# Gate sums by a scan on VectorE, squares summed on ScalarE, and a second norm stored in runs

### What does this kernel compute?

```python
h = base_weight.T[ids] + lora_A[ids] @ lora_B
x = layernorm(h)
q, k, v = x @ Wq, x @ Wk, x @ Wv                              # 256, 256, 512 wide
g = log_sigmoid(x @ gk_w1 @ gk_w2 + gk_b2) / 16
b = cumsum(g within a chunk of 64 tokens)                     # per head and feature
A = causal((q * exp(b) / 8) @ (k * exp(-b)).T)                # within a chunk
o = (q * exp(b) / 8) @ H + A @ v                              # H: state carried from the chunk before
H = exp(b_last).T * H + (k * exp(b_last - b)).T @ v
o = o / sqrt(mean(o * o over the head's 128) + 1e-5) * g_norm_w
h = h + (o * silu(x @ Wg)) @ Wo
x2 = layernorm(h)
# expert e of 8 takes positions 16 e to 16 e + 15 of every sequence: 256 tokens
h = h + (silu(x2 @ w1[e]) * (x2 @ w3[e])) @ w2[e]             # 704 wide inside
```

### What does the change do?

Four things are changed. The running sums of the gates are no longer a matmul: the gates are made transposed (features on the partitions, tokens along the row), and a scan on VectorE adds along the row, starting anew where `keep` is 0. The first chunk is laid out backwards (the host turns ids, expert weights and output accordingly), so that both chunks count away from the border. ScalarE squares each head by itself, with the sum of the squares as a second output, and VectorE's reductions are gone. The remainder of expert 0's w2 chunk is made by GpSimd. The second norm is laid out so that a pair writes runs of 16 values (64 bytes) where it wrote single values 32 bytes apart; scratch is laid out by expert and stored with two transfers a pair. The order of VectorE's work between the two gated products is changed by it. Semaphores and constants that follow from this are left out below.

```diff
-        cum_w = sb("cum_w", [P, P])
+        keep = sb("keep", [P, 2 * KT * SCAN])
...
-        gk = sb("gk", [P, 2, D])
-        e_pos = sb("e_pos", [P, KT, PT])
-        e_neg = sb("e_neg", [P, KT, PT])
+        gk = sb("gk", [P, 2 * KT * SCAN])
+        run_sum = sb("run_sum", [P, 2 * KT * SCAN])
+        e_qk = sb("e_qk", [P, 2 * KT * 2, 2, CHUNK])
...
         def x2_view(x2, j):
-            return x2[:, :].rearrange("p (e kt i j) -> p kt e i j", e=E, kt=2 * KT, i=POS)[:, :, :, :, bass.ds(j, 1)].rearrange(
-                "p kt e i j -> p kt e (i j)")
+            return x2[:, :].rearrange("p (e j kt i) -> p kt e j i", e=E, kt=2 * KT, i=POS)[:, :, :, bass.ds(j, 1), :].rearrange(
+                "p kt e o i -> p kt e (o i)")
+        def x2_of(x2, e, k):
+            return x2[:, bass.ds(e * KT * ET, KT * ET)].rearrange("p (j k n) -> p k j n", k=KT, n=2 * POS)[:, k, :, :]
...
             def store_h2(j):
                 sp.wait_ge(h2_done, j + 1)
-                sp.dma_start(scratch[:, :, bass.ds(j, 1), :].rearrange("t p j d -> p t (j d)"),
-                             Hres[:, bass.ds(j * 2, 2), :]).then_inc(h2_stored, 16)
+                for t in range(2):
+                    sp.dma_start(scratch[:, bass.ds(j, 1), t, :, :].rearrange("e o i d -> e (o i) d"),
+                                 Hres[:, bass.ds(j * 2 + t, 1), :].rearrange("p o d -> p (o d)")).then_inc(h2_stored, 16)
             with sp.Fori(0, NP) as j:
                 store_h2(j)
-            sp.wait_ge(h2_stored, 16 * NP)
+            sp.wait_ge(h2_stored, 2 * 16 * NP)
             def load_residual(e, s):
-                sp.dma_start(h_res[:, s, :].rearrange("p (t d) -> p t d", t=2),
-                             scratch[:, bass.ds(e * POS, POS), :, :].rearrange("t i j d -> (i j) t d")
-                             ).then_inc(res_in[s], 16)
+                of_half = scratch[e, :, :, :, :] if isinstance(e, int) else scratch[bass.ds(e, 1), :, :, :, :].rearrange(
+                    "o j t i d -> (o j) t i d")
+                sp.dma_start(h_res[:, s, :].rearrange("p (h d) -> p h d", h=2),
+                             of_half.rearrange("(h j) t i d -> (j t i) h d", h=2)).then_inc(res_in[s], 16)
...
+            pool.wait_ge(consts, 8)
+            nc.gpsimd.memset(keep[:, :].rearrange("p (b h n) -> p (b h) n", h=2, n=CHUNK + 1)[:, :, 0:1], 0.0).then_inc(consts, 1)
...
+                rows = slice(0, rows2(c) if isinstance(c, int) else P)
+                cols = first2(c)
+                pool.wait_ge(w2_hi_done, c + 1)
+                nc.gpsimd.tensor_tensor(e_lo[rows, cols], raw[0][rows, cols], e_hi[rows, cols].bitcast(f32),
+                                        ALU.subtract).then_inc(w2_lo_done, 1)
...
             def square(j, t):
                 act.wait_ge(pv_done, 2 * j + t + 1)
                 need(act, ss_done, 2 * j + t)
-                nc.scalar.activation(sq[:, :], o_ps[t][:, :], ACT.Square).then_inc(sq_done, 1)
+                need(act, ms_done, 2 * j + t - 1)
+                for h in range(H):
+                    cols = slice(h * DV, (h + 1) * DV)
+                    last = nc.scalar.activation(sq[:, cols], o_ps[t][:, cols], ACT.Square, accum_out=ss[:, t, h:h + 1])
+                last.then_inc(ss_done, 1)
...
-                    act.wait_ge(cum_done, j + 1)
+                    act.wait_ge(scan_done, j + 1)
                     need(act, qg_done, j)
-                    nc.scalar.activation(e_pos[:, :, :].rearrange("p k n -> p (k n)"), cum_ps[:, :], ACT.Exp).then_inc(epos_done, 1)
                     need(act, kg_done, j)
-                    nc.scalar.activation(e_neg[:, :, :].rearrange("p k n -> p (k n)"), cum_ps[:, :], ACT.Exp, scale=-1.0).then_inc(eneg_done, 1)
+                    sums = run_sum[:, :].rearrange("p (b h n) -> p b h n", h=2, n=CHUNK + 1)[:, :, :, 0:CHUNK]
+                    factors = e_qk[:, :, :, :].rearrange("p (b h) w n -> p b (h w) n", h=2)
+                    nc.scalar.activation(factors[:, :, 1:3, :], sums, ACT.Exp, scale=1.0 / GATE_NORM).then_inc(epos_done, 1)
+                    nc.scalar.activation(factors[:, :, 0::3, :], sums, ACT.Exp, scale=-1.0 / GATE_NORM).then_inc(eneg_done, 1)
...
-            def sums(j, t):
-                dve.wait_ge(sq_done, 2 * j + t + 1)
-                need(dve, ms_done, 2 * j + t - 1)
-                nc.vector.tensor_reduce(ss[:, t, :], sq[:, :].rearrange("p (h n) -> p h n", h=H), AX.X,
-                                        ALU.add).then_inc(ss_done, 1)
...
             def log_sigmoid(j):
                 dve.wait_ge(ln_done, j + 1)
-                need(dve, cum_done, j)
-                nc.vector.scalar_tensor_tensor(gk[:, :, :].rearrange("p a b -> p (a b)"), z_ps[:, :], 0.0,
-                                               lsig[:, :], ALU.min, ALU.subtract).then_inc(gk_done, 1)
+                need(dve, scan_done, j)
+                nc.vector.scalar_tensor_tensor(gk[:, :].rearrange("p (b n) -> p b n", n=SCAN)[:, :, 1:1 + S],
+                                               z_ps[:, :].rearrange("p (b n) -> p b n", n=S), 0.0,
+                                               lsig[:, :].rearrange("p (b n) -> p b n", n=S),
+                                               ALU.min, ALU.subtract).then_inc(gk_done, 1)
+            def running_sums(j):
+                need(dve, eneg_done, j)
+                dve.wait_ge(consts, 9)
+                wait_apart(dve, gk_done, j + 1, dve_passed)
+                nc.vector.tensor_tensor_scan(run_sum[:, :], keep[:, :], gk[:, :], 0.0, ALU.mult, ALU.add).then_inc(scan_done, 1)
...
             def gated_qk(j):
+                def of_blocks(x):
+                    return x.rearrange("p (b n) -> p b n", n=CHUNK)
                 dve.wait_ge(epos_done, j + 1)
+                dve.wait_ge(eneg_done, j + 1)
                 dve.wait_ge(q_done, j + 1)
                 need(dve, a_done, j)
-                nc.vector.tensor_tensor(qg[:, :, :].rearrange("p k n -> p (k n)"), q_ps[:, :],
-                                        e_pos[:, :, :].rearrange("p k n -> p (k n)"), ALU.mult).then_inc(qg_done, 1)
-                dve.wait_ge(eneg_done, j + 1)
+                nc.vector.tensor_tensor(of_blocks(qg[:, :, :].rearrange("p k n -> p (k n)")), of_blocks(q_ps[:, :]),
+                                        e_qk[:, :, 0, :], ALU.mult).then_inc(qg_done, 1)
                 dve.wait_ge(k_done, j + 1)
-                nc.vector.tensor_tensor(kg[:, :, :].rearrange("p k n -> p (k n)"), k_ps[:, :],
-                                        e_neg[:, :, :].rearrange("p k n -> p (k n)"), ALU.mult).then_inc(kg_done, 1)
+                nc.vector.tensor_tensor(of_blocks(kg[:, :, :].rearrange("p k n -> p (k n)")), of_blocks(k_ps[:, :]),
+                                        e_qk[:, :, 1, :], ALU.mult).then_inc(kg_done, 1)
...
-                if on(bk):
-                    sums(bk, 0)
                 if on(cc):
                     x2_low(cc)
                 if late(fw):
-                    sums(bk, 1)
+                    running_sums(fw)
...
-                    log_sigmoid(fw)
                     if on(bk):
                         gated(bk, 0)
-                        sums(bk, 1)
+                    log_sigmoid(fw)
+                    running_sums(fw)
...
-                if first_chunk(i):
-                    c = i - 2
-                    rows = slice(0, rows2(c) if isinstance(c, int) else P)
-                    cols = first2(c)
-                    dve.wait_ge(w2_hi_done, c + 1)
-                    nc.vector.tensor_tensor(e_lo[rows, cols], raw[0][rows, cols], e_hi[rows, cols].bitcast(f32),
-                                            ALU.subtract).then_inc(w2_lo_done, 1)
...
-            sums(L, 0)
-            sums(L, 1)
...
+            dve.wait_ge(w2_lo_done, FC)
...
-                for t in range(2):
-                    last = mm(z_ps[:, t * D:(t + 1) * D], lr_x[0:LK, 1, t * S:(t + 1) * S], lr_w[0:LK, 1, :],
+                for m in range(KT):
+                    last = mm(z_ps[:, m * PT:(m + 1) * PT], lr_w[0:LK, 1, m * P:(m + 1) * P], lr_x[0:LK, 1, :],
...
-                if on(fw):
-                    j = fw
-                    pe.wait_ge(gk_done, j + 1)
-                    for t in range(2):
-                        for m in range(KT):
-                            last = mm(cum_ps[:, m * PT + t * S:m * PT + (t + 1) * S], gk[:, t, m * P:(m + 1) * P],
-                                      cum_w[:, :], start=True, stop=True)
-                    last.then_inc(cum_done, 1)
...
-                xs = [(x2_hi[:, bass.ds(e * KT * ET + k * ET, ET)], x2_lo[:, bass.ds(e * KT * ET + k * ET, ET)])
-                      for k in range(KT)]
+                xs = [(x2_of(x2_hi, e, k), x2_of(x2_lo, e, k)) for k in range(KT)]
...
+                    last = split_mm(gu_ps[c % 3][:, g * ET:(g + 1) * ET].rearrange("p (j n) -> p j n", n=2 * POS),
...
+    def inside_out(v):
```

(46 more changed lines are left out.)

### What does the profiler show before the change?

The page is one execution under the profiler, slowest core; times in us unless marked ns, Lnnn a source line. Parts: engine busy times, 40 slices in busy tenths (PEclk is TensorE's granted clock), DMA queues, the critical chain, the costliest instruction groups (busy, mean ns, idle before and its releaser), DMA issues.

```text
span 283.8 us, 6014 instructions
## 1 busy us (share of the span) xinstructions
PE 260.4 (92%) x1920; PEld 235.3 (83%) x1920; DVE 219.1 (77%) x452; ACT 179.3 (63%) x353; POOL 117.9 (42%) x148
## 2 busy tenths in 40 slices
PE   0289899999999999999999984999999999999994
PEld 0178788988989889898897873999999999999993
DVE  3457677787778877978777686598999999899852
ACT  4156656774884767748858523576777766776731
POOL 5804033253452361534314122556656557556400
PEclk9999999999999999999999996899999999999998
DMA  4673722102011011021010015643848566450210
GB/s 123 209 273 130 230 112 42 38 1 50 28 22 57 0 39 37 0 39 37 0 37 2 0 37 187 240 122 138 297 163 261 188 209 219 175 179 0 75 38 37
DMA packets 11218, 28.89 MB, mean 102 GB/s; under 512 B 1376, under 2 KB 5984, under 8 KB 11200
## 3 DMA queue, kind: packets, MB, share of 16 engines
q1 hardware_dynamic: 10432, 26.44, 26.8%
q0 software_dynamic: 768, 2.23, 3.9%
HBM read 24.47 MB, written 4.19 MB: 101 GB/s over the span
## 4 chain that ended last, share of the span: by engine, by line
PE 82%; issue 6%; POOL 4%; DVE 3%; ACT 3%; DVEq 0%; POOLq 0%
PE bank L1014 19%; PE bank L1015 18%; PE bank L1016 18%; PE bank L1277 5%; PE bank L1276 5%; PE bank L1060 4%; PE bank L1279 3%; PE bank L1107 3%; PE bank L1087 3%; PE bank L1207 2%; PE bank L1138 1%; PE bank L1048 1%; ACT x_hi L502 1%; POOL og L394 1%; POOL G L407 1%
## 5 line engine op out<-in xcount | busy, mean ns | idle before, releaser
L491 POOL TENSOR_TENSOR e_lo<-raw,e_hi 128x512 fp32r<-128x512 f32 (+1 forms) x42 | 54.2, 1297 | 39.2 <-ACT e_hi L502 39.1
L1014 PE MATMUL bank<-x_hi,e_hi 128*128 (+1 forms) x176 | 51.5, 292 | 1.7 <-DVE x_lo L955 1.7
L1015 PE MATMUL bank<-x_lo,e_hi 128*128 (+1 forms) x176 | 50.5, 287 | 0.0
L1016 PE MATMUL bank<-x_hi,e_lo 128*128 (+1 forms) x176 | 50.4, 287 | 0.0
L502 ACT ACTIVATE e_hi<-raw 128x512 fp32r<-128x512 f32 (+2 forms) x96 | 46.9, 495 | 0.1
L992 DVE TENSOR_TENSOR o_lo<-og,o_hi 128x256 fp32r<-128x256 f32 x40 | 36.5, 913 | 6.1 <-ACT o_hi L502 4.6
L1014 PEld LDWEIGHTS bank<-x_hi,e_hi 128*128 128x128 f32 x176 | 34.5, 196 | 3.0 <-DVE x_lo L955 2.1
L1015 PEld LDWEIGHTS bank<-x_lo,e_hi 128*128 128x128 f32 x176 | 34.6, 196 | 0.0
L1016 PEld LDWEIGHTS bank<-x_hi,e_lo 128*128 128x128 f32 x176 | 34.5, 196 | 0.0
L502 ACT ACTIVATE o_hi<-og 128x256 fp32r<-128x256 f32 (+1 forms) x48 | 20.1, 418 | 16.2 <-DVE og L984 16.0
L664 ACT ACTIVATE am<-bank 128x256 f32<-128x256 f32 (+1 forms) x48 | 18.1, 378 | 17.9 <-PE bank L1016 17.9
(11 more groups left out here) (118 smaller groups left out, 665.9 us busy)
## 6 DMA issues: line engine op xcount, KB each, us to landing
raw<-w SPq DMA_DIRECT2D x16, 768.0 KB, 5.0
raw<-w SPq DMA_DIRECT2D x8, 640.0 KB, 5.3
scratch<-Hres SPq DMA_DIRECT2D x8, 256.0 KB, 2.2
sg<-scratch SPq DMA_DIRECT2D x8, 256.0 KB, 3.8
out<-v_sb SPq DMA_DIRECT2D x8, 256.0 KB, 2.6
raw<-w_attn SPq DMA_DIRECT2D x1, 1024.0 KB, 5.3
raw<-w_attn SPq DMA_DIRECT2D x1, 528.0 KB, 3.6
raw<-w_o SPq DMA_DIRECT2D x1, 512.0 KB, 4.1
```

The costliest lines, as they stand in the source:

```text
L491: nc.gpsimd.tensor_tensor(e_lo[:, a:a + n], raw[1 - s][:, a:a + n], e_hi[:, a:a + n].bitcast(f32), ALU.subtract).then_inc(w13_lo_done, 1)
L1014: mm(out, wh, xh, start=k == 0, stop=False)
L1015: mm(out, wh, xl, start=False, stop=False)
L1016: last = mm(out, wl, xh, start=False, stop=k == n - 1)
```

### How long did it take before?

| | before |
|---|---|
| time, median of 3 | 285.89 us (285.29 to 287.05) |
| the profiled execution | 285.91 us, span 283.8 us |
| TensorE busy | 260.4 us (92%) |
| VectorE busy | 219.1 us (77%) |
| ScalarE busy | 179.3 us (63%) |
| GpSimd busy | 117.9 us (42%) |
| share of the chain that ended last | TensorE 82%, issue 6%, GpSimd 4%, VectorE 3%, ScalarE 3% |
| square of 128x512 on ScalarE; sum of the squares on VectorE | 592 ns; 676 ns |
| copy of x_hi on ScalarE, plain; spread into x2_hi | 0.63 us; 1.18 us |
| subtraction on VectorE, plain; spread into x2_lo | 0.68 us; 1.13 us |
| remainder of a w2 chunk on VectorE, in the steps that have one | 615 ns |

### What did the forecast say?

The prediction took TensorE to bound the loop over sequence pairs, with VectorE setting the pace after the first gated product. Plus 3.5 minus 1.8 us gave about 287.6 us, range 282.0 to 291.5.

### Faster or slower?

New time over old: 1.022, so slower.

The changed kernel takes 291.93 us (median of 4 runs, 291.38 to 294.61), the kernel before 285.63 us beside it: a ratio of 1.022, 95% interval 1.018 to 1.026. It is slower by 6.3 us, and outside the predicted range by 0.4 us.

A forecast was written before the change was run, and what follows sets the result against it.

The forecast's parts named there:

- the matmul time is not won: Loop, TensorE: little of the 0.97 us a step of removed matmuls is won, as TensorE waits for the first product.
- an earlier factor: Strongest way to the other side: GpSimd's factor comes earlier, 0.97 us won in seven steps, 280 us; over 1% faster: 0.25.
- the term for VectorE's work between the products: Loop, VectorE between the gated products: 0.3 to 0.8 us more in each of six full steps, plus 2 to 5 us.
- the upper of the two cases assumed: Scan over 520 columns between the products: at 1.1 us, not 0.65 us, the second product comes 1.1 us late.
- The last step of the loop: Last loop step, where both sums of squares stood ahead of the gated products: perhaps 0.5 us less.
- the closing: Second norm's copies at the end, 1.10 and 1.08 us, take 0.6 and 0.7 in runs: about 1.3 us less in all.
- the squares on ScalarE fit its idle time: Loop, ScalarE: four squares of about 0.3 us each, for one of 0.6 us, fit its idle time.

### Why was the prediction right in direction and wrong in size?

**The main cause.** A step of the loop runs over VectorE's two gated products (the attention output of each sequence, scaled by a factor from GpSimd and by the output gate), and TensorE waits for each before it transposes them. The change put the scan between the products. It takes 1.24 us and waits 0.25 us for the gate combination just ahead of it, and the combination (0.68 us), which stood ahead of the first product, stands between them too. From product to product 3.25 us became 4.36 us, and the step went from 18.9 to 19.9 us. With the scan cut to 8 columns and all else left, the kernel took 285.4 us instead of 291.9 and the step was 18.9 us. With only the combination put back ahead of the first product it took 287.3 us. The step is a loop, though, and this is one half of it. The other half, from the second product over the statistics of the next norm and GpSimd's factor to the next first product, stayed at 15.5 us (15.7 before). When GpSimd made the factor earlier it fell to 14.2 us, and with the whole scan and 4.36 us still between the products the step was 18.56 us. So the loss against the kernel before needs both, the scan between the products and the late factor. What the step would be with the earlier factor and no scan, no run shows.

**Right: the matmul time is not won.** The prediction held that 0.97 us of matmuls a step would turn into waiting, because what follows them on TensorE needs the first product, and that needs GpSimd's factor, which nothing made earlier. In the changed trace TensorE waits 1.41 us there. The factor was not all that the first product waited for in the kernel before: the combination, which had waited for ScalarE's logarithm, let it begin only 0.09 us after the factor was ready. In the changed kernel the combination is out of the way and the factor alone decides. The proof is the run in which GpSimd made this factor ahead of the next pair's deviation and nothing else was altered: the step fell to 18.56 us and the kernel to 283.6 us, 1% faster than before the change. So the change did free TensorE; the order of four small operations on GpSimd kept the gain from being used. The prediction named an earlier factor as the way to a faster kernel, and took it as not given by this change; both were right. It put that way at 280 us, all of the 0.97 us won and the scan cheap; with the scan at its full price 0.35 us a step was won.

**Wrong: the term for VectorE's work between the products.** It was put at 0.3 to 0.8 us for each of six steps, after taking 0.25 us of idle time and some earlier ends on ScalarE off. The distance between the products grew by 1.1 us and the step by 0.9 to 1.0 us in the third to fifth step (0.5 and 0.6 us in the first two). The scan costs 1.9 times a plain pass (1.15 us from its start to the next one's, against 0.60), which is the upper of the two cases assumed. The combination costs not 0.6 but 0.93 us, as the scan needs its result and starts 0.25 us after its end; this wait was not counted. The catching was there: from the normalisation to the second product it is 1.23 us and was 1.63, as VectorE no longer waits there for a copy of ScalarE. So 0.93 + 1.15 - 0.6 (the sum of squares, which left) - 0.4 = 1.1 us. The Trainium skill has a price for the scan in "DVE: opcode table, instruction layouts, handler registers and perf-mode slots", section "6. Datapath and trigger behaviour": the scan hands its result back to an earlier stage and runs at half throughput. The trace agrees, with 1.15 against 0.60 us.

**Wrong: terms left out.** The sum of the changes, read from the two traces, is as follows. Up to the first product of the first pair the changed kernel has lost 1.5 us (41.52 against 40.00). Of this 0.5 us is there at the first gate combination already (24.41 against 23.88), before any scan, and no run explains it. The other 1.0 us comes behind it, and the scan is most of that: the first step also has a scan ahead of its normalisation, with nothing taken away for it, and with the scan cut to 8 columns it is 16.25 us from the combination to the first product, instead of 17.11 (16.12 before the change). The prediction had no term for the opening. The next five steps add 4.1 us. The sixth adds 2.5 us between its products, of which 1.1 is the scan as elsewhere and 1.4 a collision: GpSimd's remainder began at 142.22, VectorE's scan at 142.31, and the scan took 2.30 us instead of 1.24; GpSimd's next remainder then took 1.67 us instead of 0.73. Holding GpSimd back until the scan was over gave 292.5 us, no gain by the median: the next pass of VectorE met it instead, and the distance fell by 0.44 us only. At the same granted clock (0.994) its span is 0.4 us shorter (289.2 against 289.6 us, the middle ones). What the whole collision costs the kernel stays open. The last step of the loop was to give 0.5 us and gave none (from the second product of the sixth step to the last product of all it is 26.69 us, and was 26.58).

**Right: the closing.** From the last gated product to the last x2_lo (the remainder of the second norm) it is 10.4 us instead of 11.4: 1.0 of the 1.3 us that were forecast, from passes of 0.6 to 0.7 us where they took 1.1. The experts take another 1.3 us less in the two traces (106.5 against 107.8 us); no run takes this apart, and the granted clock differs little between the two executions (0.76 in 8 us at the experts' start before, 0.79 after; 0.98 over all of the experts in both). 1.5 + 4.1 + 2.5 + 0.1 - 1.0 - 1.3 = 5.9 us, the difference of the spans, where the prediction had 1.7. The steps account for 3.1 us of the miss (1.4 of them the collision), the opening for 1.5, the last step for 0.6 and the closing for 0.2. The 1.3 us of the experts work the other way and were not foreseen: by luck the miss is that much smaller.

**Half right: the squares on ScalarE fit its idle time.** They do in the changed kernel: the sums for the first product are there 1.5 us before GpSimd takes them up. But put alone into the kernel before, they made it 289.0 us, a ratio of 1.010. One square of 512 columns held ScalarE 0.52 us, four of 128 with their sums 1.02 us, and the gate logarithms in the list behind them came late for the triangle matmuls. Idle time later in a step pays for nothing that stands in front of a critical operation. In the changed kernel the copy behind the squares is 0.6 us shorter and no matmul waits for the gates, so the traces suggest that the cost is hidden there; no run takes this apart.

### What carries over to other kernels?

When work is taken from the busiest engine, look at what it waits for next: if that is not earlier, the time becomes a wait, and an order change on a small engine may be what releases it. Work moved to an engine with idle time has to be put where it is idle; here 0.6 us of work on the wrong side of one product cost 4.6 us. In this kernel a scan cost about twice a plain pass, with a wait for its input on top: price it so before it is laid on a path. And a step that runs in a loop over several engines can be shortened at either half: here the whole loss went by an order change on GpSimd, with the scan left where it was.

### What did the runs show of the hardware?

The scan and GpSimd's subtraction exclude each other. A scan of 8 columns takes 0.17 us, and 1.23 us when GpSimd's 1.29 us subtraction, begun 0.09 us before, was running (starts at 137.89 and 137.98). The other way round, in the run with the earlier factor GpSimd's power of 128x4 values took 1.82 us instead of 1.01 where it began 0.22 us after a scan (116.42 and 116.20). VectorE passes from SBUF with a single tensor input are caught too: the normalisation took 1.70 us instead of 0.72 beside GpSimd. The Trainium skill says as much in "SBUF — State Buffer", section "Terms": one port pair is shared by the two engines, is locked for the whole instruction, and the loser is blocked. The traces here agree, with the numbers above, but for a small operation that begins first: where the power of 128x4 values began 0.21 us ahead of a scan (41.88 and 42.09, in the run with the earlier factor), it took its usual 1.01 us and the scan its 1.24 us. Not every pass of VectorE is caught: in the kernel before, its second gated product, which reads PSUM, began 0.06 us after a subtraction of GpSimd (138.02 and 137.96), and took 1.13 us, as in the other steps.

A sum as second output of ScalarE's square is an instruction of its own in the trace (ACTIVATION_READ_ACCUMULATOR), and a square of 128 columns with it keeps the next one waiting 0.26 us: two squares in four parts cost 1.0 us a step more than two whole ones.
